# A reciprocal moved to ScalarE, even early slices, held down products and rewritten lists in a macaron block

## Chip, cores, metric

One Trainium2 chip, all 8 of its cores; each core runs the same program on its own 512 tokens. The metric is the device time of the slowest core in microseconds (us). Engines: TensorE (PE for matmuls, PEld for weight loads), VectorE (DVE), ScalarE (ACT), GpSimd (POOL), and SyncE (SP), which issues the DMAs.

## The reference

Input x is 4 sequences of 1024 tokens with D = 512. Three stages follow each other:

```python
x = x + 0.5 * ffn(layernorm(x))     # W x + b, plus a LoRA update by the two best of 8 experts (rank 16 each)
x = x + attn(layernorm(x))
x = x + 0.5 * ffn(layernorm(x))     # the same weights again
...
# attn:
qkv = rms(x) @ w_qkv.T;  q, k, v = split(qkv);  q, k = rms(q), rms(k)
w = exp(k)
y = sigmoid(q) * (cumsum(w * v) / (cumsum(w) + 1e-6))     # along the sequence
u, g = split(y @ w_swiglu.T)                              # 2048 each
out = x + (u * silu(g)) @ w_out.T
```

## The kernel before

Two cores share a sequence. A core works on eight tiles of 128 tokens in stage 1: tiles 0 to 3 are the prefix (the half sequence before its own; zeros, where there is none) and only feed the running sums, tiles 4 to 7 are its own. All matrix products run in fp32r with every operand split into a high part (a copy by ScalarE, `hi`) and a low part (a subtraction by VectorE or GpSimd, `lo`), so that each product is three matmuls: high x high, high x low, low x high.

**Order.** Nothing is scheduled at run time. Each engine follows a written list of `name:tile` entries (`PE_STAGE1`, `DVE_STAGE1`, `ACT_STAGE1`, `POOL_STAGE1`, `SP_STAGE1`, and the `..._TAIL` lists), in that order, and waits on semaphores. An entry that has to wait holds everything behind it on its engine.

**Stage 1 (first FFN, attention).** For each tile: `T1` transposes the normed rows, `AGh`/`AGl` are the LoRA and gate products, `Whh`/`Whl`/`Wlh` the FFN product, `TG`, `WBh`, `WBl` the LoRA part; then `T2` and the K, V, Q products. `ksq`, `kscale`, `kexp` (ScalarE, GpSimd, ScalarE) make w from K, `wv` multiplies by V. For the core's own tiles `TW`, `TWV` and `TE` transpose w, wv and exp(-q); VectorE runs the cumulative sums (`scanw`, `scanv`) and forms the denominator (1 + exp(-q)) x cumsum(w) in `den`; `recipa` and `recipb` invert it in two halves of 256 columns; `ymul` multiplies by the numerator; `yhi` and `ylo` split y. Tile 7, the last, does the final three steps in halves (`ymula`, `yhia`, `yloa` and `...b`). `warm` entries are matmuls on zeros before the first real work.

**Stage 2 (SwiGLU).** 16 slices f of 128 hidden columns, their weights streamed as records of three parts, each split by ScalarE and VectorE two slices ahead. Per slice: gate and up product (24 matmuls), tanh on ScalarE, two multiplies on VectorE, the high copy (ScalarE) and low part (VectorE, `hlo_ready`) of h, then the down product (`pe_down`), which accumulates four token tiles into `bank_o`. `PASSES` takes slices 0 to 9 with all 512 tokens, then slices 10 to 15 with tokens 0 to 255 and again with tokens 256 to 511. The products of slices 0 and 1 begin before y is complete: `early_gate` and `early_up` take three token tiles, and `pe_stage2` adds the fourth when `last_ylo` says so.

**Tail (second FFN).** The same FFN steps for the four own tiles, from `x2` (residual) to `x3` (result) and the store. The steps of tiles 0 and 1 run under passes 16 to 21 (`PE_UNDER`, `DVE_UNDER`, `ACT_UNDER`), the rest in the tail lists.

```python
PASSES = ([(f, ALL) for f in range(SPLIT_F)] + [(f, FRONT) for f in range(SPLIT_F, NF)]
          + [(f, BACK) for f in range(SPLIT_F, NF)])
```

## Time and profile before

| | us |
|---|---|
| runs (median, lowest, highest of 3) | 278.2, 277.78, 278.33 |
| the profiled execution's own time | 277.7 |
| its span, from first to last instruction (slowest core) | 275.9 |
| spans of the eight cores | 275.0 to 275.9 |
| busy TensorE / VectorE / ScalarE / GpSimd | 269.4 / 184.7 / 106.0 / 84.9 |

The profile is of one execution, on its slowest core. The span leaves out 1.8 us of the execution's own time around it. Matmuls overlap in the records: the duration shown of one is longer than the distance to the next. The granted TensorE clock is 0.998 or more of full speed on all cores.

### The profile page before, as it was taken

What the parts mean: (1) busy time and instruction counts of PE and PEld (TensorE: products, weight loads), DVE (VectorE), ACT (ScalarE), POOL (GpSimd) and SP (SyncE); (2) the same over time, 40 slices, a digit from 0 to 9 for tenths busy, and PEclk for the clock granted to TensorE, in tenths of its full rate; (3) what the DMA queues carried; (4) which work ended last, traced back from release to release, by engine and by line L of the source; (5) the groups of instructions that cost most, each with busy time, mean ns of one, the idle gap of its engine ahead of it and who ended that gap; (6) DMA issues with size and microseconds to landing.
All of it is one profiled execution on the core that took longest, in us unless ns stands there. A gap on an engine that the chain in (4) does not pass through costs nothing.

```text
span 275.9 us, 4283 instructions; the slowest of 8 cores (275.0 to 275.9 us)
## 1 busy us (share of the span) xinstructions
PE 269.4 (98%) x1468; PEld 229.3 (83%) x1468; DVE 184.7 (67%) x437; ACT 106.0 (38%) x208; POOL 84.9 (31%) x161
## 2 busy tenths in 40 slices
...
GB/s 162 283 208 114 223 8 125 142 0 4 0 114 0 72 46 1 2 0 114 116 114 115 86 42 103 114 116 114 48 146 148 3 2 0 0 2 0 0 42 114
DMA packets 5925, 21.00 MB, mean 76 GB/s; under 512 B 912, under 2 KB 912, under 8 KB 5904
## 3 DMA queue, kind: packets, MB, share of 16 engines
...
## 4 chain that ended last, share of the span: by engine, by line
PE 65%; DVE 5%; POOL 4%; issue 2%; ACT 1%; POOLq 0%; DVEq 0%; ACTq 0%
PE bank_o L417 5%; PE bank_o L418 5%; PE bank_o L419 5%; PE bank_o L437 4%; PE bank_g L417 3%; PE bank_g L419 3%; PE bank_g L418 3%; PE bank_u L417 3%; PE bank_u L419 3%; PE bank_u L418 3%; PE side_a L419 2%; PE side_a L417 2%; PE side_a L418 2%; PE side_b L419 2%; PE side_b L417 2%
## 5 line engine op out<-in xcount | busy, mean ns | idle before, releaser
L1148 POOL TENSOR_TENSOR skip<-skip,half_bias 128x512 f32<-128x512 f32 x4 | 5.2, 1300 | 117.1 <-DVE body_tok L828 117.1
L804 DVE TENSOR_TENSOR res<-raw,res 128x512 fp32r<-128x512 f32 (+2 forms) x34 | 25.3, 772 | 3.7 <-ACT res L668 3.4
L668 ACT ACTIVATE h_hi<-hid 128x256 fp32r<-128x256 f32 (+1 forms) x22 | 11.3, 516 | 35.9 <-DVE hid L1004 35.9
L668 ACT ACTIVATE res<-raw 128x512 fp32r<-128x512 f32 (+2 forms) x36 | 23.4, 681 | 2.3 <-DMA raw<-resident 1.5
L437 PE MATMUL bank_o<-res,xt_hi 128*128 128x512 f32 x80 | 22.3, 406 | 0.0
L804 DVE TENSOR_TENSOR h_lo<-hid,h_hi 128x256 fp32r<-128x256 f32 (+1 forms) x22 | 12.9, 588 | 12.8 <-ACT h_hi L668 12.8
L998 DVE SCALAR_TENSOR_TENSOR hid<-hid,bank_g 128x256 f32<-128x256 f32 (+1 forms) x14 | 7.2, 515 | 18.0 <-ACT hid L782 18.0
L437 PE MATMUL side_b<-res,xt_hi 128*128 128x512 f32 x64 | 17.8, 402 | 0.0
L437 PE MATMUL bank_u<-res,xt_hi 128*128 128x512 f32 x64 | 17.3, 401 | 0.0
L437 PEld LDWEIGHTS bank_o<-res,xt_hi 128*128 128x128 f32 x80 | 14.1, 188 | 3.4 <-DVE x L929 0.3
L998 DVE SCALAR_TENSOR_TENSOR hid<-hid,side_a 128x512 f32<-128x512 f32 (+1 forms) x8 | 4.7, 587 | 17.4 <-ACT hid L782 17.3
L417 PE MATMUL bank_o<-res,h_hi 128*128 128x512 f32 x40 | 15.8, 395 | 0.0
L419 PE MATMUL bank_o<-res,h_lo 128*128 128x512 f32 x40 | 15.7, 393 | 0.0
L418 PE MATMUL bank_o<-res,h_hi 128*128 128x512 f32 x40 | 15.7, 392 | 0.0
L782 ACT ACTIVATE hid<-bank_g 128x256 f32<-128x256 f32 (+1 forms) x14 | 6.4, 460 | 23.5 <-PE bank_g L419 23.5
L703 ACT ACTIVATE norm<-x,mv 128x512 f32<-128x512 f32 x16 | 11.5, 718 | 8.6 <-DVE mv L824 8.6
L437 PEld LDWEIGHTS bank_u<-res,xt_hi 128*128 128x128 f32 x64 | 11.6, 188 | 2.7 <-issue 0.5
L437 PE MATMUL side_a<-res,xt_hi 128*128 128x512 f32 x48 | 13.4, 403 | 0.0
L437 PEld LDWEIGHTS side_b<-res,xt_hi 128*128 128x128 f32 x64 | 11.5, 189 | 2.2
L822 DVE BATCH_NORM_STATS2 bn<-x 128x6 f32<-128x512 f32 x16 | 11.0, 687 | 3.0 <-DMA x<-x_rows 2.7
L804 DVE TENSOR_TENSOR rec_lo<-raw,rec_hi 128x512 fp32r<-128x512 f32 x18 | 12.7, 730 | 0.3
L417 PE MATMUL bank_g<-y_hi,res 128*128 128x256 f32 (+1 forms) x36 | 11.6, 322 | 0.0
...
## 6 DMA issues: line engine op xcount, KB each, us to landing
...
x<-x_rows SPq DMA_DIRECT2D x8, 256.0 KB, 4.1
...
out_rows<-skip SPq DMA_DIRECT2D x4, 256.0 KB, 2.0
...
body_tok<-resident SPq DMA_DIRECT2D x1, 256.0 KB, 9.4
```

The costliest lines, as they stand in the source:

```text
L417: pe.matmul(acc, st_hi, mv_hi, start=start, stop=False)
L418: pe.matmul(acc, st_hi, mv_lo, start=False, stop=False)
L419: return pe.matmul(acc, st_lo, mv_hi, start=False, stop=stop)
L437: last = pe.matmul(acc, part[:, kt * P:(kt + 1) * P], res[:, weight, o + kt * D:o + (kt + 1) * D], start=kind == "hh" and kt == 0, stop=st ...
L668: act.activation(dst, src, ACT.Copy).then_inc(S[ready], 1)
L703: act.activation(norm[k][:, :], rows, ACT.Identity, bias=mv_of[k][n % 2][:, 0:1], scale=-1.0).then_inc(S[f"norm{k}"], 1)
L782: act.activation(hid[:, toks], hidden_banks(p)[0][:, toks], ACT.Tanh, scale=0.5)\
L804: dve.tensor_tensor(lo, src, f32(hi), ALU.subtract).then_inc(S[ready], 1)
L822: o(dve.bn_stats(bn6[:, :], rows))
L998: dve.scalar_tensor_tensor(out=hid[:, toks], in0=hid[:, toks], scalar=1.0, in1=gate[:, toks], op0=ALU.add, op1=ALU.mult).then_inc(S["gate_ ...
L1148: pool.tensor_tensor(skip[t][:, :], skip[t][:, :], half_bias[:, :], ALU.add).then_inc(S["resid3"], 1)
```

## The change

- The reciprocal of the denominator becomes exp(-ln(d)) on ScalarE (`ln`, `rc`, into a buffer `guess`) and one Newton step on VectorE (`nt`: two passes over the tile; `nta`, `ntb` in halves for tile 7). ScalarE loads the table set that has Ln and Exp at its start and the set that has Exp and Tanh between stage 1 and stage 2.
- The early products take two token tiles and the late ones the other two (`EARLY_TILES`).
- Stage 2 runs all 16 slices with 512 tokens. The down products of slices 10 to 13 do only token tiles 0 and 1 in the loop; those of tiles 2 and 3, and all of slices 14 and 15, stand in the tail list as `dn:4f+t`. Their h is kept in eight further buffers, which share memory with buffers of stage 1.
- The whole second FFN is in the tail lists. Its last tile's product, LoRA part, `x3` and store go in two halves of 256 columns (`Xhh`, `Xhl`, `Xlh`; `WBh:3`/`WBl:3` and `WBh:4`/`WBl:4`; `x3:3` and `x3:4`).
- The stage 1 lists hold the same entries (179 on TensorE) in another order, with the reciprocal's entries replaced on VectorE and added on ScalarE. The bias load moves ahead of x:2 and piece 3 on SP.

The loops of `act_stage2` and `dve_stage2` (not shown) change from passes to slices.

```diff
 PE_STAGE1 = (
-    "warm:0 warm:1 warm:2 warm:3 warm:4 T1:0 warm:5 warm:6 T1:1 warm:7 AGh:0 AGl:0 warm:8 Whha:0 AGh:1 AGl:1  "
...
-    "Klh:4 Qhha:4 TPW:4 Qhhb:4 TPV:4 Qlha:4 Qlhb:4 Qhla:4 Qhlb:4 TW:4 Wlh:5 WBh:5 WBl:5 T1:7 AGh:6 AGl:6  "
...
-    "TE:5 Qhh:6 Qhl:6 T2:7 Qlh:6 Vhh:6 TW:6 Vhl:6 Vlh:6 TE:6 Qhh:7 Khh:7 Khl:7 Klh:7 TWV:6 Qhl:7 Qlh:7 Vhh:7  "
-    "TW:7 Vhl:7 Vlh:7 TE:7 early_gate:0 TWV:7 early_up:0 early_gate:1 early_up:1")
+    "warm:0 warm:1 warm:2 warm:3 warm:4 T1:0 warm:5 T1:1 warm:6 warm:7 AGh:0 AGh:1 AGl:0 warm:8 AGl:1 Whha:0  "
...
+    "Khh:4 Khl:4 Klh:4 Qhha:4 TPW:4 WBh:5 Qhhb:4 WBl:5 TPV:4 Qlha:4 Qlhb:4 AGl:6 TW:4 Qhla:4 Qhlb:4 Vhh:4  "
...
+    "Klh:6 Qhh:6 Qhl:6 T2:7 Qlh:6 Vhh:6 Vhl:6 Vlh:6 TW:6 Khh:7 Khl:7 Klh:7 TE:6 TWV:6 Qhh:7 Qhl:7 Qlh:7 TW:7  "
+    "Vhh:7 Vhl:7 TE:7 Vlh:7 early_gate:0 TWV:7 early_up:0 early_up:1 early_gate:1")
 DVE_STAGE1 = (
...
-    "recipb:5 T2lo:7 scanw:6 wv:6 den:6 recipa:6 recipb:6 scanv:6 ymul:6 scanw:7 wv:7 den:7 recipa:7 scanv:7  "
-    "ymula:7 recipb:7 yloa:7 ymulb:7 ylob:7")
...
+    "rlc:1 x1:6 st2:6 choice:7 gating:7 wv:5 nt:4 TGlo:7 T2lo:6 x1:7 st2:7 scanv:5 den:5 T2lo:7 nt:5 scanw:6  "
+    "wv:6 den:6 scanv:6 nt:6 scanw:7 den:7 ymul:6 wv:7 nta:7 scanv:7 ymula:7 ntb:7 ymulb:7 yloa:7 ylob:7")
 ACT_STAGE1 = (
...
-    "T2hi:6 qsq:5 qexp:5 yhi:4 ksq:6 norm2:7 kexp:6 T2hi:7 skip:7 qsq:6 qexp:6 yhi:5 ksq:7 kexp:7 qsq:7  "
-    "yhi:6 qexp:7 yhia:7 yhib:7")
...
+    "ex:7 norm2:6 T2hi:6 TGhi:7 skip:6 yhi:4 norm2:7 ksq:6 ln:5 T2hi:7 qsq:6 rc:5 kexp:6 qexp:6 ksq:7 ln:6  "
+    "yhi:5 rc:6 kexp:7 qsq:7 skip:7 qexp:7 lna:7 rca:7 lnb:7 yhi:6 rcb:7 yhia:7 yhib:7")
 POOL_STAGE1 = (
-    "rstd1:0 rstd1:1 lo:2 lo:3 bias:0 resid1:0 resid1:1 rstd1:2 resid1:2 rstd1:3 resid1:3 lo:4 rstd2:0  "
...
-    "kscale:2 accw:2 accv:2 rstd1:6 rstd2:3 kscale:3 accw:3 rstd2:4 accv:3 skipab:4 kscale:4 resid1:5  "
...
+    "rstd1:0 rstd1:1 bias:0 lo:2 lo:3 resid1:0 rstd1:2 resid1:1 rstd1:3 lo:4 resid1:2 resid1:3 rstd1:4  "
...
+    "kscale:2 rstd1:5 accw:2 rstd2:4 kscale:3 skipab:4 accv:2 accw:3 accv:3 kscale:4 resid1:5 rstd1:6  "
...
 SP_STAGE1 = (
-    "x:0 x:1 piece:0 piece:1 piece:2 gbias:0 x:2 piece:3 x:3 bias:0 piece:4 piece:5 piece:6 x:4 piece:7  "
-    "piece:8 piece:9 x:5 x:6 rec:0 const:0 rec:1 x:7")
...
-SPLIT_F = NF - PLACES
-ALL, FRONT, BACK = slice(0, BODY), slice(0, BODY // 2), slice(BODY // 2, BODY)
-PASSES = ([(f, ALL) for f in range(SPLIT_F)] + [(f, FRONT) for f in range(SPLIT_F, NF)]
-          + [(f, BACK) for f in range(SPLIT_F, NF)])
-BACK_FROM = NF
+    "x:0 x:1 piece:0 piece:1 piece:2 gbias:0 bias:0 x:2 piece:3 piece:4 x:3 piece:5 piece:6 piece:7 x:4  "
+    "piece:8 piece:9 x:5 x:6 x:7 const:0 rec:0 rec:1")
...
+LATE_F = NF - PLACES
 
 EARLY = 2
-EARLY_TOKS, LATE_TOKS = slice(0, BODY - P), slice(BODY - P, BODY)
+EARLY_TILES = (2, 2)
 
 SPLIT_AHEAD = 2
...
-PE_UNDER = {17: "T:0",
-            18: "T:1 AGh:0 AGl:0",
-            19: "AGh:1 AGl:1",
-            20: "TG:0",
-            21: "Whh:0 TG:1"}
...
 PE_TAIL = (
-    "Whl:0 Wlh:0 WBh:0 WBl:0 T:2 Whh:1 Whh:2 T:3 AGh:2 AGl:2 Whh:3 AGh:3 Whl:1 AGl:3 Wlh:1 TG:2 Whl:2 WBh:1  "
-    "Wlh:2 WBl:1 WBh:2 WBl:2 TG:3 Whl:3 Wlh:3 WBh:3 WBl:3")
+    "dn:56 dn:57 dn:42 dn:60 dn:61 dn:46 dn:50 dn:54 dn:58 dn:62 T:0 dn:43 dn:47 dn:51 T:1 AGh:0 dn:55 AGl:0  "
+    "Whh:0 T:2 AGh:1 AGl:1 dn:59 dn:63 TG:0 Whh:1 Whl:0 Whl:1 AGh:2 AGl:2 Wlh:0 T:3 Whh:2 Whl:2 TG:1 WBh:0  "
+    "AGh:3 AGl:3 Xhh:0 Xhh:1 WBl:0 TG:2 Wlh:1 WBh:1 WBl:1 Wlh:2 WBh:2 WBl:2 TG:3 Xhl:0 Xlh:0 WBh:3 WBl:3  "
+    "Xhl:1 Xlh:1 WBh:4 WBl:4")
...
+        with ExitStack() as stage1:
+            rows8 = [stage1.enter_context(nc.sbuf_tensor(name, [P, D], F32)) for name in (
+                "x0_0", "x0_1", "x0_2", "x0_3", "w_tok", "wv_tok", "w_acc", "wv_acc")]
+        x0, (w_tok, wv_tok, w_acc, wv_acc) = rows8[:4], rows8[4:]
+        late8 = [sb(f"h_late{i}", [P, BODY], F32R) for i in range(8)]
...
+        def y_part(n, half):
+
+            if half is None:
+                return n - PRE, yf[(n - PRE) % 2], guess[:, :]
+            kts = slice(half * KT // 2, (half + 1) * KT // 2)
+            return TPC - 1 + half, by_kt(yf[(n - PRE) % 2])[:, kts, :], by_kt(guess[:, :])[:, kts, :]
...
+        def h_place(f):
+
+            i = 2 + f - LATE_F if LATE_F <= f < LATE_F + 4 else f % 2
+            return h_hi[i], h_lo[i]
...
-                pe.wait_ge(S["yhi_ready"], TPC - 1)
-                pe.wait_ge(S["ylo_ready"], TPC - 1)
...
-                pe_hidden(pe, hidden_banks(p)[0], p, 0, EARLY_TOKS, range(KT))
+                pe_hidden(pe, hidden_banks(p)[0], p, 0, early_toks(p), range(KT))
...
-        def pe_down(pe, p):
-
-            f, toks = PASSES[p]
+        def early_toks(f):
+            return slice(0, EARLY_TILES[f] * P)
+
+        def late_toks(f):
+            return slice(EARLY_TILES[f] * P, BODY)
+
+        def pe_down(pe, f, t):
+
             pe.wait_ge(S["rec_lo_ready"], part_count(f, 2))
-            pe.wait_ge(S["hlo_ready"], p + 1)
+            pe.wait_ge(S["hlo_ready"], f + 1)
             w_hi, w_lo = rec(f, 2, width=D)
-            for t in range(toks.start // P, toks.stop // P):
-                cols = slice(t * P, (t + 1) * P)
-                mm3(pe, bank_o[t][:, :], h_hi[p % 2][:, cols], h_lo[p % 2][:, cols], w_hi, w_lo,
-                    f == 0, f == NF - 1).then_inc(S["out_done"], 1)
+            hi, lo = h_place(f)
+            cols = slice(t * P, (t + 1) * P)
+            last = mm3(pe, bank_o[t][:, :], hi[:, cols], lo[:, cols], w_hi, w_lo, f == 0, f == NF - 1)
+            if f < LATE_F:
+                last.then_inc(S["out_done"], 1)
+            elif f == NF - 1:
+                last.then_inc(S["last_out"], 1)
 
         def pe_stage2(pe):
 
+            pe.wait_ge(S["yhi_ready"], TPC - 1)
+            pe.wait_ge(S["ylo_ready"], TPC - 1)
             pe.wait_ge(S["last_ylo"], 1)
             for p in range(EARLY):
                 for part in range(2):
                     b = hidden_banks(p)[part]
-                    pe_hidden(pe, b, p, part, LATE_TOKS, range(KT // 2))
+                    pe_hidden(pe, b, p, part, late_toks(p), range(KT // 2))
                     pe.wait_ge(S["last_ylo"], 2)
-                    pe_hidden(pe, b, p, part, LATE_TOKS, range(KT // 2, KT))\
+                    pe_hidden(pe, b, p, part, late_toks(p), range(KT // 2, KT))\
                         .then_inc(S[("g_done", "u_done")[part]], 1)
...
+            for f in range(NF):
+                if f >= EARLY:
...
-                    pe.wait_ge(S["h_ready"], read_before(p))
-                    pe_hidden(pe, up, f, 1, toks, range(KT)).then_inc(S["u_done"], 1)
-                if p:
-                    pe_down(pe, p - 1)
-                for name, t in fixed(PE_UNDER.get(p, "")):
-                    pe_stage3(pe, name, t)
-            pe_down(pe, len(PASSES) - 1)
+                    pe.wait_ge(S["h_ready"], f - 1)
+                    pe_hidden(pe, up, f, 1, slice(0, BODY), range(KT)).then_inc(S["u_done"], 1)
+                if 0 < f < NF - 1:
+                    for t in range(TPC if f - 1 < LATE_F else TPC // 2):
+                        pe_down(pe, f - 1, t)
...
+            if name == "dn":
+                pe_down(pe, *divmod(t, TPC))
+                return
+            if name[0] == "X":
+                pe_last_product(pe, name[1:], t)
+                return
+            if t >= TPC - 1 and name[:2] == "WB":
+                pe_last_lora_b(pe, name, t - TPC + 1)
+                return
...
+        LAST_BANKS = bank_o[TPC - 1], side_a
...
+        def pe_last_product(pe, kind, half):
+
+            k, n, (tok, weight) = TAIL[TPC - 1], TILES + TPC - 1, KIND[kind]
+            part = xt(k, n)[tok]
...
+            for kt in range(KT):
+                at = O_W + kt * D + half * D // 2
+                pe.matmul(LAST_BANKS[half][:, 0:D // 2], part[:, kt * P:(kt + 1) * P], res[:, weight, at:at + D // 2],
+                          start=kind == "hh" and kt == 0, stop=False)
...
+            elif name[:2] in ("ln", "rc"):
+                half = "ab".index(name[-1]) if name[2:] else None
+                i, rows, near = y_part(n, half)
+                if name[:2] == "ln":
+                    act.wait_ge(S["den_ready"], m + 1)
+                    if m > 0 and half != 1:
+                        act.wait_ge(S["recip_ready"], i)
+                    act.activation(near, rows, ACT.Ln).then_inc(S["ln_ready"], 1)
+                else:
+                    act.wait_ge(S["ln_ready"], i + 1)
+                    act.activation(near, near, ACT.Exp, scale=-1.0).then_inc(S["guess_ready"], 1)
...
+            elif name in ("nt", "nta", "ntb"):
+
+                i, rows, near = y_part(n, None if name == "nt" else "ab".index(name[-1]))
+                dve.wait_ge(S["guess_ready"], i + 1)
                 dve.wait_ge(S["den_ready"], m + 1)
-                dve.reciprocal(rows, rows).then_inc(S["recip_ready"], 1)
+                dve.scalar_tensor_tensor(out=rows, in0=rows, scalar=-1.0, in1=near, op0=ALU.mult, op1=ALU.mult)\
+                    .then_inc(S["newton_order"], 1)
+                dve.wait_ge(S["newton_order"], i + 1)
+                dve.scalar_tensor_tensor(out=rows, in0=rows, scalar=2.0, in1=near, op0=ALU.add, op1=ALU.mult)\
+                    .then_inc(S["recip_ready"], 1)
...
+        def dve_last_x3(dve, half):
+            k, cols = TAIL[TPC - 1], slice(half * D // 2, (half + 1) * D // 2)
+            rows = skip[TPC - 1][:, cols]
+            dve.wait_ge(S["wb_done1"], TILES + TPC + half)
+            dve.wait_ge(S["resid3"], TPC)
+            dve.scalar_tensor_tensor(out=rows, in0=LAST_BANKS[half][:, 0:D // 2], scalar=scale_of[k][0][:, 1:2],
+                                     in1=rows, op0=ALU.mult, op1=ALU.add).then_inc(S["x3_ready"], 1)
...
-            for t in range(TPC):
+            for t in range(TPC - 1):
                 sp.wait_ge(S["x3_ready"], t + 1)
...
+            for half in range(2):
+                cols = slice(half * D // 2, (half + 1) * D // 2)
+                sp.wait_ge(S["x3_ready"], TPC + half)
+                sp.dma_start(out[(TPC - 1) * P:TPC * P, cols], skip[TPC - 1][:, cols]).then_inc(out_stored, 16)
+            sp.wait_ge(out_stored, 16 * (TPC + 1))
...
+            act.preload_act_table_set("natural_log_exp_and_others")
             for name, n in fixed(ACT_STAGE1):
                 act_stage1(act, name, n)
+            act.preload_act_table_set("exp_and_others")
             act_stage2(act)
```

## Rows read from the trace of the kernel before

**Rows 1.** The page's first line, its part 1, and the engine shares of part 4 (the chain).

```profile
span 275.9 us, 4283 instructions; the slowest of 8 cores (275.0 to 275.9 us)
...
PE 269.4 (98%) x1468; PEld 229.3 (83%) x1468; DVE 184.7 (67%) x437; ACT 106.0 (38%) x208; POOL 84.9 (31%) x161
...
PE 65%; DVE 5%; POOL 4%; issue 2%; ACT 1%; POOLq 0%; DVEq 0%; ACTq 0%
```

**Rows 2.** Waits of TensorE: instruction <- releaser: us in all, times, longest.

```profile
PE side_b L423 <- ACT norm L703: 1.1, 1, 1.1
PE bank_o L423 <- ACT body_tok L756: 0.5, 1, 0.5
PE bank_o L423 <- POOL wv_acc L1126: 0.4, 1, 0.4
```

**Rows 3.** Timeline of TensorE, first products: start, us shown, operation, count [idle before].

```profile
8.80 0.61 PE L507 MATMUL bank_g<-w_acc 128*128 128x128 f32 x4
9.17 0.76 PE L456 MATMUL bank_o<-res,xt_hi 128*128 128x272 f32 x4
```

**Rows 4.** Timeline of TensorE at the hand-over from stage 1 to stage 2.

```profile
120.67 0.34 PE L417 MATMUL side_a<-y_hi,rec_hi 128*128 128x384 f32 x1
...
124.83 0.22 PE L417 MATMUL bank_g<-y_hi,rec_hi 128*128 128x128 f32 x1
...
130.14 0.45 PE L417 MATMUL bank_o<-rec_hi,h_hi 128*128 128x512 f32 x1
```

**Rows 5.** Timeline of TensorE in a whole and in a half pass.

```profile
132.99 0.39 PE L417 MATMUL bank_g<-y_hi,res 128*128 128x512 f32 x1
...
138.56 0.39 PE L417 MATMUL bank_o<-rec_hi,h_hi 128*128 128x512 f32 x1
...
209.28 0.28 PE L417 MATMUL bank_g<-y_hi,rec_hi 128*128 128x256 f32 x1
...
212.10 0.39 PE L417 MATMUL bank_o<-res,h_hi 128*128 128x512 f32 x1
```

**Rows 6.** VectorE by line and form: busy us, mean ns of one.

```profile
L969 DVE RECIPROCAL w_acc<-w_acc 128x256 f32<-128x256 f32 x4 | 6.9, 1736 | 0.1
```

**Rows 7.** Timeline of VectorE, end of stage 1, and a later pass.

```profile
119.01 1.49 DVE L887 TENSOR_TENSOR_SCAN body_tok<-const,carry_wv,bank_o 128x128 f32<-128x128 f32 x4
...
120.74 0.42 DVE L979 TENSOR_TENSOR w_acc<-w_acc,body_tok 128x256 f32<-128x256 f32 x1
...
124.44 1.90 DVE L804 TENSOR_TENSOR res<-raw,res 128x512 fp32r<-128x512 f32 x3
126.95 0.69 DVE L998 SCALAR_TENSOR_TENSOR hid<-hid,bank_g 128x512 f32<-128x512 f32 x1 [0.61 <-ACT hid L782]
...
129.12 0.69 DVE L804 TENSOR_TENSOR h_lo<-hid,h_hi 128x512 fp32r<-128x512 f32 x1 [0.70 <-ACT h_hi L668]
...
138.83 0.69 DVE L1004 TENSOR_TENSOR hid<-hid,bank_u 128x512 f32<-128x512 f32 x1 [0.33 <-PE bank_u L419]
140.22 0.69 DVE L804 TENSOR_TENSOR h_lo<-hid,h_hi 128x512 fp32r<-128x512 f32 x1 [0.70 <-ACT h_hi L668]
```

**Rows 8.** Timeline of ScalarE, its first instruction.

```profile
0.72 1.28 ACT L703 ACT_TABLE_LOAD   x1 [0.72 <-PEq L1257]
```

**Rows 9.** Timeline of ScalarE at the hand-over.

```profile
123.47 0.42 ACT L668 ACTIVATE y_hi<-w_acc 128x256 fp32r<-128x256 f32 x1 [1.85 <-DVE w_acc L979]
123.79 1.66 ACT L668 ACTIVATE res<-raw 128x512 fp32r<-128x512 f32 x3
126.32 0.60 ACT L782 ACTIVATE hid<-bank_g 128x512 f32<-128x512 f32 x1 [0.87 <-PE bank_g L419]
```

**Rows 10.** Timeline of TensorE and VectorE at the end.

```profile
272.30 0.40 PE L479 MATMUL bank_o<-res,gt_lo 128*128 128x512 f32 x1
...
272.73 0.75 DVE L1035 SCALAR_TENSOR_TENSOR skip<-bank_o,scale,skip 128x512 f32<-128x512 f32 x1 [1.29 <-PE bank_o L479]
```

**Rows 11.** DMA issues: KB each, median us from issue to landing.

```profile
out_rows<-skip SPq DMA_DIRECT2D x4, 256.0 KB, 2.0
```

More of the change, by code:

```diff
@@ L190, in build_program @@
         one_half = sb("one_half", [P, 2])
-        x0 = [sb(f"x0_{i}", [P, D]) for i in range(4)]
+        with ExitStack() as stage1:
[3 more added lines that the diff above has]
+        late8 = [sb(f"h_late{i}", [P, BODY], F32R) for i in range(8)]
+        guess = sb("guess", [P, D])
         x1 = sb("x1", [P, D])
@@ L207, in build_program @@
         h_lo = [sb(f"h_lo{i}", [P, BODY], F32R) for i in range(2)]
+        h_hi, h_lo = h_hi + late8[:4], h_lo + late8[4:]
         TAIL = range(3, 3 + TPC)
@@ L364, in rec, with outs, hidden_banks @@
             return rec_hi[f % PLACES][:, cols], rec_lo[f % PLACES][:, cols]
-        def outs(p):
-            return sum((toks.stop - toks.start) // P for _, toks in PASSES[:p + 1])
-        def hidden_banks(p):
-            return (side_a, side_b) if p % 2 and p < BACK_FROM else (bank_g, bank_u)
-        def read_before(p):
-            return p if p > BACK_FROM else p - 1
+        def outs(f):
+            assert f < LATE_F
+            return TPC * (f + 1)
+        def hidden_banks(f):
+            return (side_a, side_b) if f % 2 else (bank_g, bank_u)
+        def h_place(f):
+            i = 2 + f - LATE_F if LATE_F <= f < LATE_F + 4 else f % 2
+            return h_hi[i], h_lo[i]
         def sp_x(sp, n):
@@ L976, in dve_stage1 @@
                 _, _, rows = y_half(n, half)
-                dve.wait_ge(S["recip_ready"], 2 * m + half + 1)
+                dve.wait_ge(S["recip_ready"], m + half + 1)
                 dve.wait_ge(S["cumwv_ready"], TPC)
```

130 lines of the change are left out of this document (66 added, 64 removed), and 41 rows, old and new, of tables (ACT_STAGE1, DVE_STAGE1, PE_STAGE1, POOL_STAGE1).

## The prediction

> **What bounds the kernel now.** I read the page's first line and part 1 first. The profiled execution spans 275.9 us on its slowest core, and TensorE is busy for 98% of it; in the chain that ended last TensorE holds 65% and no other engine more than 5% [rows 1]. A busy TensorE can still be a waiting one, so the second view is the waits of that engine. Of its four waits one lies under the warm-up; the others are one of 1.1 us before the real work begins and two of 0.4 and 0.5 us later [rows 2]. From about 9 us on, when the first AG product starts [rows 3], the kernel is therefore a queue of matmuls with less than 1 us of holes worth naming. Time can be won only by fewer or cheaper matmuls, by those holes, and after the last matmul; it can be lost wherever another engine comes too late for TensorE. What VectorE and ScalarE spend counts only where TensorE waits for them.
>
> The third view is the timeline of TensorE by stretches, for the price of one matmul from start to start. Shown durations overlap, so the price is the distance between two rows divided by the count between them. The next views are the timelines of VectorE and ScalarE at the hand-over from stage 1 to stage 2, and the end.
>
> **Early slices: 3+1 token tiles become 2+2.** Before, each of the four early products (gate and up of f = 0, 1) is 12 matmuls of 384 columns and later 12 of 128. From 120.67 to 124.83 us there are 24 of 384 columns: 0.173 us each. From 124.83 to 130.14 there are 48 of 128: 0.111 each [rows 4]. A step of 256 columns is not in that stretch, but the half passes have it: 24 of them from 209.28 to 212.10, 0.1175 each, where a 512 step takes 5.57/24 = 0.232 [rows 5]. So a 128-column step costs nearly as much as one of 256. Before: 48 x (0.173 + 0.111) = 13.6 us; after: 96 x 0.1175 = 11.3. The term is -2.35 us. The Trainium skill (TensorE: Matmul & The Clock Gate, Back-to-back issue gap) has an isolated gap of N/2.4 + 2.5 ns; by that both cuts cost the same (about 0.22 us a pair, an estimate from that page) and the term would be 0. The 128-column rows at 0.111 contradict it here.
>
> **Stage 2 in whole passes.** Six slices (f = 10 to 15) went through in two halves of 256 columns, 12 x 24 steps; now 6 x 24 steps of 512. By the rows of one half pass that is 33.8 against 33.4 us; if a half step were exactly half of a whole one, no gain. I take -0.2, bounds 0 and -0.4. The down products are as many as before, only moved.
>
> **Held down products and the tail.** The tail's first work depends on f = 15: the last up product must go through the multiply, the high copy and the low part before dn:60. In a whole pass the multiply starts 0.27 us after TensorE has gone on (138.56 to 138.83) and the low part ends at 140.91: 2.35 us in all [rows 5, 7]. In front of dn:60 stand dn:56, 57 and 42, nine steps, 9 x 0.232 = 2.09. The wait is +0.3. After that dn:61, 46, 50, 54, 58 and 62 (4.2 us) hide x2, statistics and norm of tile 0 before T:0 (three passes of 0.7 or less, about 2.3 us), dn:43, 47 and 51 (2.1 us) hide its high and low copies, and 55, 59, 63 and the W products hide the gating. If these covers were gone, each token tile would show its 2 to 3 us. Walking the four tiles on TensorE's and VectorE's lists with those prices I find no other wait above 0.1 us. What was under passes 16 to 21 before moves here with its whole cost, so it is neither saved nor added. The end of the sum's range takes 0 to +1.
>
> **Reciprocal.** Eight RECIPROCALs of 256 columns at 1.74 us leave VectorE, 13.9 us [rows 6]; the Newton step brings 6 passes of 512 and 4 of 256 columns, at 0.69 and 0.42 [rows 7], 5.8 us. ScalarE gets Ln and Exp: 6 of about 0.6 and 4 of 0.42 us, 5.3 us [rows 9]. None of it is on TensorE's path by itself. What counts is tile 7, the last. After its TWV:7 TensorE has three early steps left, 3 x 12 x 0.1175 = 4.2 us, where it had 6.2 (three times 12 x 0.173). VectorE needs from the scan 1.73 (119.01 to 120.74), ymula 0.42, ntb 0.85, ymulb 0.42, yloa 0.42: 3.85 us [rows 7], plus some 0.3 to hear of the transposes and the rest of nta, which stands before scanv. I take +0.3 for waiting on last_ylo, bounds 0 and +1.5.
>
> **The table switch at the hand-over.** The change loads a second table set on ScalarE between yhib:7 and the three high copies of f = 2. Those stand ahead of tanh(0) in ScalarE's queue; behind them wait VectorE's three low parts, which stand ahead of the gate step. The one load in the trace takes 1.28 us [rows 8]. Before, yhib ends at 123.89; the third low part ends at 126.34, 2.45 later; from the gate step's start to the end of h_lo it is 2.86 (126.95 to 129.81) [rows 7, 9], and the first down product started at 130.14 [rows 4] without a wait. After: 1.28 + 2.45 + 2.86 = 6.6 us from yhib's end to the first down product. TensorE starts the late slices when yloa is done, which is when yhib ends, and has 48 x 0.1175 = 5.6 us of them. It waits +1.0. Bounds: 0, if TensorE comes a microsecond later than VectorE, and +2.3, if the switch holds the engine for the length of the load once more; nearest is the one row, which shows 1.28 and nothing beside it, so I take +1.0. The Trainium skill (ScalarE: Activation LUTs, What ACT_TABLE_LOAD costs) states 1.28 us and a drain of 1.38 for every switch. The trace agrees with the first and shows no drain at its one load; with it this term would be +2.4.
>
> **Lists of stage 1.** The same 179 entries for TensorE in another order, so its work is equal; only holes count. The 0.4 before TPV:4 goes, as rstd2:4 no longer stands ahead of accv:3 on GpSimd; the 0.5 before TE:6 goes, as Khh:7, Khl:7 and Klh:7 now stand ahead of it: -0.9 [rows 2]. One more warm entry comes between T1:1 and AGh:0: +0.4 (8.80 to 9.17) [rows 3]. The bias load goes ahead of x:2 and piece 3 in SP's queue and bias:0 ahead of lo:2 and lo:3 on GpSimd, so WBh:0 may wait: +0.2. kexp:7 now stands behind ln:6, yhi:5 and rc:6. From the end of TE:6 TensorE has TWV:6 and Q of tile 7, 4 x 0.111 + 12 x 0.232 = 3.2 us, before TW:7; den:6, three activations and kexp:7 need about 0.27 + 0.7 + 3 x 0.6 + 0.7 = 3.5: +0.3. Together 0.0, bounds -0.9 (holes gone, nothing new) and +2.
>
> **The end.** The last matmul starts at 272.30, x3 runs from 272.73 for 0.75 us, and the store lands 2.0 us after its issue [rows 10, 11]. The last tile now ends in two halves: a 256-column x3 saves 0.3, the shorter last matmul 0.1; of the store half the bytes are left, which is worth between 0 and 1.0, I take 0.2, as most of so short a time is not bytes. -0.6, bounds -0.4 and -1.4.
>
> **Sum.** -2.35 - 0.2 + 0.3 + 0.3 + 1.0 + 0.0 - 0.6 = about -1.5 us. The profiled execution took 277.7 us, 0.5 under the median of the three runs, 278.2; from the median this gives 276.7 us.
>
> **Rivals.** *(a) The hand-over is covered.* VectorE loses 8 us net of work before it; if tile 7's y comes a microsecond ahead of TensorE, the waits of 0.3 and 1.0 vanish: 275.4, and 274.5 if the new small holes of stage 1 (0.9) stay away too. Against it: scanw:6 to ylob:7 follow each other on VectorE almost without room. *(b) The switch holds ScalarE twice as long.* +1.3: 278.0, no change. For it: no row shows a load in the middle of ScalarE's work, and the skill's page on ScalarE has a drain beside the load. Against it: the row of the first load. *(c) Slower: ScalarE's queue at tile 7.* kexp:7 waits behind ln:6, which waits for den:6, which stands behind scanw:6 and wv:6 on VectorE. What den:6 is late, TW:7, scanw:7 and everything to ylob:7 is late, one for one, and TensorE has only 4.2 us of other work there. From 1.5 us of lateness beyond my walk the gain is gone; at 2.5 us the time is 279.2. For it: ten more activations in a queue that runs in order, with a walk that already ends 0.3 late. Against it: VectorE has 8 us less to do. *(d) The 2+2 cut is no cheaper,* if a step costs by its columns alone: +2.35, 279.0. The 128-column and 256-column rows [rows 4, 5] speak against it; it is what the TensorE page's gap would make of it.
>
> **Chances.** Forecast (275.9 to 277.6) 0.47; (a) 0.22; (b) 0.13; (c) 0.15; (d) 0.03. The range reaches into (a) and (c): 274.6 to 278.8; the likeliest case alone spans 275.9 to 277.6. A difference under 0.2% (0.55 us) can't be told from none with this kernel. Faster: the forecast, (a) and a little of (b), 0.70. Same: most of (b) and the mild end of (c), 0.14. Slower: the rest, 0.16.
>
> **What would show it.** Right: early rows of 256 columns 0.117 apart; a second table load between yhib's copy and the copies of f = 2, with TensorE idle for about 1 us before the first bank_o product of stage 2; 0.3 us idle before dn:60 and hardly any after; about 0.4 us less from last matmul to end. Wrong: idle TensorE of more than 1 us in all between 60 and 115 us, a hand-over wait near 0 or above 2, or a tail in which VectorE is waited for.

## The result: 276.18 us against 278.11, ratio 0.9931

Six runs of each on one chip: 276.18 us median (275.13 to 276.90) after, 278.11 (277.78 to 278.33) before; ratio 0.9931, 95% interval 0.9907 to 0.9956. The prediction was 276.7 (274.6 to 278.8).

The page of the kernel after: its first line, the busy times, the chain by engine [rows 1].

```profile
span 274.8 us, 4029 instructions; the slowest of 8 cores (272.3 to 274.8 us)
...
PE 267.4 (97%) x1339; PEld 223.5 (81%) x1339; DVE 170.7 (62%) x422; ACT 109.8 (40%) x207; POOL 84.7 (31%) x161
...
PE 90%; DVE 3%; DMA 2%; ACT 2%; issue 1%; POOL 0%; SPq 0%; POOLq 0%; DVEq 0%
```

The first line already says half of what was not foreseen: the slowest core ends 2 us behind most of the others. Spans and mean granted clock of two cores of that execution:

```profile
core 0: 274.8 us, clock 0.994
...
core 4: 272.5 us, clock 1.000
```

So two cores are read here: core 4, an ordinary one, and core 0. TensorE's waits on core 0 (in all, times, longest); core 4 has the second, and 0.3 in the third, but not the first:

```profile
PE side_b L420 <- ACT norm L747: 2.1, 1, 2.1
...
PE bank_o L414 <- DVE h_lo L859: 1.1, 2, 0.8
PE bank_o L420 <- ACT body_tok L800: 0.2, 1, 0.2
```

Of the waits of before [rows 2] the one for wv_acc (TPV:4) is gone; the one for body_tok stands ahead of another transpose (TE:7); the one for h_lo is new.

Timeline of TensorE on core 4: end of the warm-up, first AG product, early slices, late slices, first down product, the last step ahead of dn:60 and dn:60, last matmul.

```profile
8.19 1.06 PE L504 MATMUL bank_g<-w_acc 128*128 128x128 f32 x8
9.01 0.76 PE L453 MATMUL bank_o<-res,xt_hi 128*128 128x272 f32 x4
...
112.78 0.66 PE L420 MATMUL bank_o<-const,body_tok 128*128 128x128 f32 x4 [0.25 <-ACT body_tok L800]
...
114.22 0.28 PE L414 MATMUL bank_g<-y_hi,rec_hi 128*128 128x256 f32 x1
...
120.31 0.31 PE L414 MATMUL bank_g<-y_hi,rec_hi 128*128 128x256 f32 x1
...
125.87 0.28 PE L416 MATMUL side_b<-y_hi,rec_lo 128*128 128x256 f32 x1
126.97 0.47 PE L414 MATMUL bank_o<-rec_hi,h_hi 128*128 128x512 f32 x1 [0.81 <-DVE h_lo L859]
...
239.88 0.40 PE L416 MATMUL bank_o<-res,h_late 128*128 128x512 f32 x1
240.53 0.47 PE L414 MATMUL bank_o<-res,h_hi 128*128 128x512 f32 x1 [0.24 <-DVE h_lo L859]
...
269.52 0.28 PE L708 MATMUL side_a<-res,gt_lo 128*128 128x256 f32 x1
```

From 125.87 to 126.97 are 1.10 us where a step takes 0.117: a wait of 0.98. From 239.88 to 240.53 are 0.65 where a step takes 0.23: a wait of 0.41. These places in all eight cores (each time is the median of the eight, in us from the start of the span):

| place | before | after | stretch before | after | change | predicted |
|---|---|---|---|---|---|---|
| first AG product | 8.74 | 9.36 | 8.74 | 9.36 | +0.62 | +0.4 |
| first early slice | 115.32 | 114.44 | 106.58 | 105.08 | -1.50 | -0.4 |
| first late slice | 124.16 | 120.51 | 8.84 | 6.07 | -2.77 | -2.36 |
| first down product | 129.47 | 127.19 | 5.31 | 6.68 | +1.37 | +1.31 |
| last matmul | 271.63 | 269.74 | 142.16 | 142.55 | +0.39 | +0.1 |
| end | 275.27 | 272.72 | 3.64 | 2.98 | -0.66 | -0.6 |

The predicted column sorts the terms by stretch (the lists' bias, TW:7 and two holes are the second row; the 2.35 are -2.66 ahead of the first late slice and +0.31 behind it; the +0.3 for last_ylo stands ahead of it too, the +1.0 of the table load behind it). The median core gains 2.55 us, more than predicted. The time follows the slowest core: it stands 0.6 above the median core before (22 runs on another chip) and 1.2 after (the six runs), and what lies between the longest span and the device time is 1.79 before and 2.08 after. 2.55 - 0.6 - 0.3 = 1.65; the two medians differ by 1.93, and on that other chip the kernel before has 277.85.

The kernels below ran on four other chips, each beside the kernel before on the same one. Three runs of the kernel before, of 300 to 312 us with a mean clock of 0.82 to 0.88 on some cores, are left out of ratios and counts, and on the chip of whole_end, before_k7_first and after_again, which grants several cores a clock near 0.99 under every kernel, single cores at 0.998 or more are read.

### The profile page after: what moved, and what is told of

Its sections match the earlier page's. It is cut to its first block, busy times and chain, and to the rows that moved or that the text cites. A ratio compares the mean times of both kernels' runs of the same rounds, so it can differ in the third digit from the quotient of the medians.

```text
span 274.8 us, 4029 instructions; the slowest of 8 cores (272.3 to 274.8 us)
## 1 busy us (share of the span) xinstructions
PE 267.4 (97%) x1339; PEld 223.5 (81%) x1339; DVE 170.7 (62%) x422; ACT 109.8 (40%) x207; POOL 84.7 (31%) x161
## 4 chain that ended last, share of the span: by engine, by line
PE 90%; DVE 3%; DMA 2%; ACT 2%; issue 1%; POOL 0%; SPq 0%; POOLq 0%; DVEq 0%
PE bank_o L434 9%; PE bank_u L434 8%; PE side_b L434 7%; PE side_a L434 6%; PE bank_o L414 5%; PE bank_o L416 5%; PE bank_o L415 5%; PE bank_o L420 3%; PE bank_g L414 3%; PE bank_g L416 3%; PE bank_g L415 3%; PE side_a L414 2%; PE side_b L416 2%; PE bank_u L414 2%; PE side_b L414 2%; PE side_a L416 2%
## 5 line engine op out<-in xcount | busy, mean ns | idle before, releaser
L1117 POOL TENSOR_SCALAR ve<-mv 128x1 f32<-128x1 f32 x12 | 2.9, 244 | 132.6 <-DVE mv L879 132.1
L434 PE MATMUL bank_o<-res,xt_hi 128*128 128x512 f32 x72 | 19.2, 400 | 0.0
L1058 DVE SCALAR_TENSOR_TENSOR hid<-hid,side_a 128x512 f32<-128x512 f32 x8 | 5.5, 688 | 21.6 <-ACT hid L837 21.5
L1058 DVE SCALAR_TENSOR_TENSOR hid<-hid,bank_g 128x512 f32<-128x512 f32 x8 | 5.5, 687 | 19.8 <-ACT hid L837 19.8
L712 ACT ACTIVATE h_hi<-hid 128x512 fp32r<-128x512 f32 x12 | 7.6, 632 | 24.6 <-DVE hid L1064 24.6
L837 ACT ACTIVATE hid<-side_a 128x512 f32<-128x512 f32 x8 | 4.8, 599 | 23.0 <-PE side_a L416 22.7
L859 DVE TENSOR_TENSOR h_lo<-hid,h_hi 128x512 fp32r<-128x512 f32 x12 | 8.3, 693 | 8.4 <-ACT h_hi L712 8.4
L837 ACT ACTIVATE hid<-bank_g 128x512 f32<-128x512 f32 x8 | 4.8, 596 | 20.9 <-PE bank_g L416 20.9
L414 PE MATMUL bank_o<-res,h_hi 128*128 128x512 f32 x32 | 12.7, 398 | 0.2 <-DVE h_lo L859 0.2
L416 PE MATMUL bank_o<-res,h_lo 128*128 128x512 f32 x32 | 12.6, 393 | 0.0
L415 PE MATMUL bank_o<-res,h_hi 128*128 128x512 f32 x32 | 12.5, 392 | 0.0
```

The lines of the kernel that those rows point to most:

```text
L414: pe.matmul(acc, st_hi, mv_hi, start=start, stop=False)
L415: pe.matmul(acc, st_hi, mv_lo, start=False, stop=False)
L416: return pe.matmul(acc, st_lo, mv_hi, start=False, stop=stop)
L434: last = pe.matmul(acc, part[:, kt * P:(kt + 1) * P], res[:, weight, o + kt * D:o + (kt + 1) * D], start=kind == "hh" and kt == 0, stop=st ...
L712: act.activation(dst, src, ACT.Copy).then_inc(S[ready], 1)
L837: act.activation(hid[:, :], hidden_banks(f)[0][:, :], ACT.Tanh, scale=0.5)\
```

## The hand-over, and the clock at the start

ScalarE of the kernel after, core 4 [rows 8, 9]: yhib, second table load, copies of f = 2, first tanh.

```profile
119.82 0.42 ACT L712 ACTIVATE y_hi<-w_acc 128x256 fp32r<-128x256 f32 x1 [0.84 <-DVE w_acc L1039]
120.25 1.28 ACT L1260 ACT_TABLE_LOAD   x1
121.55 1.68 ACT L712 ACTIVATE res<-raw 128x512 fp32r<-128x512 f32 x3
123.13 0.58 ACT L837 ACTIVATE hid<-bank_g 128x512 f32<-128x512 f32 x1
```

VectorE of it, core 4 [rows 7, 10]: ymulb, yloa, gate step and low part of f = 0; the second half of the last x3.

```profile
119.36 0.43 DVE L1039 TENSOR_TENSOR w_acc<-w_acc,body_tok 128x256 f32<-128x256 f32 x1
119.70 0.42 DVE L859 TENSOR_TENSOR y_lo<-w_acc,y_hi 128x256 fp32r<-128x256 f32 x1
...
124.03 0.68 DVE L1058 SCALAR_TENSOR_TENSOR hid<-hid,bank_g 128x512 f32<-128x512 f32 x1
...
126.13 0.69 DVE L859 TENSOR_TENSOR h_lo<-hid,h_hi 128x512 fp32r<-128x512 f32 x1 [0.70 <-ACT h_hi L712]
...
269.84 0.48 DVE L1105 SCALAR_TENSOR_TENSOR skip<-side_a,scale,skip 128x256 f32<-128x256 f32 x1 [0.81 <-PE side_a L708]
```

yloa ends at 120.12, 0.2 before TensorE wants it (120.31): no wait for tile 7's y, but no room either. The load takes 1.28 us and the next copy starts 0.02 later. The Trainium skill (ScalarE: Activation LUTs, What ACT_TABLE_LOAD costs) has a drain of 1.38 beside the load; this switch in the middle of ScalarE's work shows none, and the measurement decides.

The start of core 0, TensorE after the first transpose group [rows 3]: warm-up entry 5, T1:1, entries 6 and 7, first AG product.

```profile
6.11 0.61 PE L504 MATMUL bank_g<-w_acc 128*128 128x128 f32 x4
8.84 1.00 PE L420 MATMUL side_b<-const,norm 128*128 128x128 f32 x4 [2.12 <-ACT norm L747]
9.63 1.92 PE L504 MATMUL bank_g<-w_acc 128*128 128x128 f32 x8
11.20 0.57 PE L453 MATMUL bank_o<-res,xt_hi 128*128 128x272 f32 x1
```

Busy time of TensorE, granted clock (PEclk), DMA share and GB/s by stretch on core 0:

```profile
7.00:8.00 1.00, 0.00 (x0) 1.00 1.04 311
...
9.00:12.00 3.00, 3.00 (x15) 0.50 0.93 252
12.00:14.00 2.00, 2.00 (x18) 0.90 1.02 332
```

T1:1 needs the norm of tile 1, which stands behind ScalarE's copy of the first weight piece in ScalarE's queue. That copy starts 1.15 us later than on core 4 (7.52 against 6.37), as it waits for the piece; T1:1 waited 2.12 us, and from 9 to about 12.4 us the granted clock was 0.50, the level of 1.2 GHz. The eight warm-up matmuls took 1.92 us instead of 1.06; from T1:1 to the first AG product are 2.36 us instead of 1.31. Entry 6, which the change put behind T1:1, had shortened that pause by nearly half a microsecond before.

## Experiments

**Early cut alone.** The kernel before with the 2+2 cut:

```diff
-EARLY_TOKS, LATE_TOKS = slice(0, BODY - P), slice(BODY - P, BODY)
+EARLY_TOKS, LATE_TOKS = slice(0, BODY - 2 * P), slice(BODY - 2 * P, BODY)
```

> The kernel before with one edit: the early slices are cut 2+2 tiles instead of 3+1. Theory of the step price with the y chain: early steps 0.1175 apart, 2.35 us less TensorE work, but tile 7's y and the first tanh stand where they stood, so TensorE waits for last_ylo (about 1.0 and 0.5 us) and the gain is 0.6 to 1.0: 277.3. Rival (terms add up, as in the prediction's sum): 275.8. Rival (a step costs by its columns alone): no change, 278.1, early steps of 256 columns a good 0.14 apart.

Measured 276.99 us against 277.94, ratio 0.9976 (0.9965 to 0.9987). TensorE at the late slices of core 1: the last early step, then twice a wait for yloa and ylob.

```profile
121.63 0.28 PE L419 MATMUL side_b<-y_hi,rec_lo 128*128 128x256 f32 x1
122.75 0.39 PE L417 MATMUL bank_g<-y_hi,rec_hi 128*128 128x256 f32 x1 [0.84 <-DVE y_lo L804]
...
123.99 0.38 PE L417 MATMUL bank_g<-y_hi,rec_hi 128*128 128x256 f32 x1 [0.26 <-DVE y_lo L804]
```

The steps are 0.117 apart, as priced, but the cut alone brings less than half of its 2.35 us (0.95 in the time, 0.68 on the median core of the profiled execution): tile 7's y, made with RECIPROCAL, comes too late for it.

**The cut undone in the changed kernel.**

```diff
-EARLY_TILES = (2, 2)
+EARLY_TILES = (3, 3)
-    ... TE:7 Vlh:7 early_gate:0 TWV:7 early_up:0 ...
+    ... TE:7 Vlh:7 TWV:7 early_gate:0 early_up:0 ...
```

> The changed kernel with the early slices cut 3+1 tiles again, and TWV:7 ahead of the first of them, since that slice now has to wait for tile 6. Theory: 384-column steps 0.173 apart and 128-column steps 0.111 apart cost 2.35 us more than 96 of 256 columns, and the first early slice waits 1.5 to 2 us for the low part of tile 6, which GpSimd ends some 3 us after TE:7; first down product 4 us later than in the changed kernel, time 280 (279.5 to 280.5). Rival: a step costs by its columns; then only the wait for tile 6 is lost: 277.8 to 278.

Measured 280.51 against 277.90, ratio 1.0131 (1.0078 to 1.0184). On core 4, whose clock stays at 1.000, first early slice to first down product are 130.97 - 117.26 = 13.71 us; in the changed kernel 126.97 - 114.22 = 12.75, of which 0.98 is the hand-over's wait and 0.44 TWV:7, so 11.33: the cut is worth 2.38. The first early slice comes 3 us later. TensorE on core 1, TWV:7 and the first early slice:

```profile
115.45 0.65 PE L420 MATMUL bank_o<-const,wv_tok 128*128 128x128 f32 x4 [1.17 <-DVE wv_tok L1000]
117.41 0.41 PE L414 MATMUL bank_g<-y_hi,rec_hi 128*128 128x384 f32 x1 [1.30 <-issue]
```

and its clock behind that (same columns as above):

```profile
118.00:119.00 1.00, 1.00 (x6) 0.55 0.09 16
119.00:121.00 2.00, 2.00 (x8) 0.50 0.00 0
121.00:123.00 2.00, 2.00 (x12) 0.87 0.00 0
```

Behind the two waits the clock falls on this and three other cores. On three more, cores 0, 4 and 6, the same two waits leave it at 1.00 (on core 2 it fell at the start), so the waits alone do not decide it. The 2.38 is read on a core at full clock; part of the 280.51 is the low clock. So 2+2 has a second use that the prediction did not see: it needs only tiles 4 and 5 early, and TensorE is spared these waits.

**RECIPROCAL back on VectorE.** Ln, Exp and the second table set go from ScalarE:

```diff
-                dve.scalar_tensor_tensor(out=rows, in0=rows, scalar=-1.0, in1=near, ...)
-                dve.scalar_tensor_tensor(out=rows, in0=rows, scalar=2.0, in1=near, ...)
+                dve.reciprocal(rows, rows).then_inc(S["recip_ready"], 1)
```

> The changed kernel with RECIPROCAL on VectorE in place of Ln, Exp and the Newton step (one of 512 columns for tiles 4 to 6, two of 256 for tile 7); ScalarE has one table set only and no second load. All else as changed. Theory: VectorE's chain at tile 7 decides; two passes more of 1.74 for tile 6 and 0.9 twice for tile 7 make yloa some 3 us later, TensorE waits that long for it at the late early-slices and wins back 1.0 at the first down product; time 278 (277.5 to 279). Rival: the reciprocal is beside the path, and what is left is the table load that goes: 275.2.

Measured 278.23 against 277.94, ratio 1.0003 (0.9985 to 1.0021); 276.4 to 277.0 in the four of twelve runs in which no core has a clock of 0.994. VectorE on core 6: the reciprocals of tile 6 and of tile 7's halves, then yloa and ylob.

```profile
110.21 3.35 DVE L1024 RECIPROCAL body_tok<-body_tok 128x512 f32<-128x512 f32 x1
...
117.08 1.74 DVE L1024 RECIPROCAL w_acc<-w_acc 128x256 f32<-128x256 f32 x1
...
120.82 1.74 DVE L1024 RECIPROCAL w_acc<-w_acc 128x256 f32<-128x256 f32 x1
...
122.94 0.99 DVE L859 TENSOR_TENSOR y_lo<-w_acc,y_hi 128x256 fp32r<-128x256 f32 x2
```

TensorE on core 6 at TE:7, TWV:7 and the first late slice:

```profile
113.55 0.66 PE L420 MATMUL bank_o<-const,body_tok 128*128 128x128 f32 x4 [0.30 <-ACT body_tok L800]
...
117.22 0.66 PE L420 MATMUL bank_o<-const,wv_tok 128*128 128x128 f32 x4 [0.66 <-DVE wv_tok L1000]
...
123.50 0.36 PE L414 MATMUL bank_g<-y_hi,rec_hi 128*128 128x256 f32 x1 [1.39 <-DVE y_lo L859]
```

On the median core yloa ends 2.6 us later than with the Newton step (122.97 against 120.34), and TensorE waits for it. The first early slice comes about where the changed kernel has it (114.59 against 114.44; 115.32 before), so the new lists keep most of their gain with the old chain. The first late slice comes at 123.12 instead of 120.51: these waits eat the whole 2.35 of the cut. The first down product comes at 128.85 instead of 127.19; the hand-over's wait is gone with the load, as foreseen. The median core ends at 274.29, between 272.72 in the changed kernel and 275.27 before: of its gain of 2.55 us 1.57 hang on the cheaper reciprocal and 0.98 do not. That the median time equals that of the kernel before comes from the low clock on top of this: a core at 0.994 shows in 8 of the 12 runs. Where in those runs the clock fell is not known.

**One list move alone.** The kernel before with K of tile 7 ahead of TE:6:

```diff
-    ... Vlh:6 TE:6 Qhh:7 Khh:7 Khl:7 Klh:7 TWV:6 ...
+    ... Vlh:6 Khh:7 Khl:7 Klh:7 TE:6 Qhh:7 TWV:6 ...
```

> The kernel before with one edit: Khh:7, Khl:7 and Klh:7 stand ahead of TE:6 in TensorE's list, as in the change. Theory: the hole of 0.69 us ahead of TE:6 goes and nothing takes its place, so from the first AG product to the first early slice it is 105.7 instead of 106.4 us. Rival: the exponential of Q tile 6, or what hangs on the later TE:6, comes back as a wait at TWV:6 or at the early slices; then the stretch stays at 106.2 or more.

One run. On core 1 (clock 0.999) the stretch is 107.24 us, as the rival has it, but the wait comes back at a place that neither named, TE:7. TensorE at TE:7 and ScalarE ahead of it:

```profile
115.83 0.66 PE L423 MATMUL bank_o<-const,body_tok 128*128 128x128 f32 x4 [1.31 <-ACT body_tok L756]
```

```profile
114.57 0.63 ACT L668 ACTIVATE y_hi<-body_tok 128x512 fp32r<-128x512 f32 x1 [2.55 <-DVE body_tok L973]
115.11 0.67 ACT L756 ACTIVATE body_tok<-side_a,q_r 128x512 f32<-128x512 f32 x1
```

The hole of 0.69 is gone, but TE:6 is later, and behind it den:6, two RECIPROCALs, tile 6's y and its copy, which stands ahead of qexp:7 in ScalarE's queue: 1.31 us of wait at TE:7. The change has the same move together with the Newton step and qexp:7 ahead of yhi:6. The Newton step is not needed for it: recip_vector has the move, that order and RECIPROCAL, and waits only 0.30 us at TE:7. That the order is what does it is argued from this chain; other entries differ too, and it was not tried alone.

**Table load moved** behind rcb:7, into idle time:

```diff
-    ... yhi:6 rcb:7 yhia:7 yhib:7")
+    ... yhi:6 rcb:7 switch:7 yhia:7 yhib:7")
-            act.preload_act_table_set("exp_and_others")
             act_stage2(act)
```

> The changed kernel with the second table load moved on ScalarE from behind yhib:7 to behind rcb:7, where ScalarE stands idle for 2.3 us; exp and copy are in both table sets. Theory: the load of 1.28 us delays the three high copies of f = 2, the first tanh and the first down product; moved, it costs nothing, and TensorE's wait of 1.0 us ahead of the first down product of stage 2 falls to 0.0 to 0.1; time 275.2. Rival: the wait comes from tile 7's y (ymulb, yhib, ylob), which ends at the same place; then it stays at 0.7 or more and the time at 276.2.

Measured 274.17 against 277.94, ratio 0.9865 (0.9847 to 0.9884). ScalarE on core 5: rcb:7, load, yhia:

```profile
116.50 0.40 ACT L814 ACTIVATE guess<-guess 128x256 f32<-128x256 f32 x1
116.92 1.28 ACT L821 ACT_TABLE_LOAD   x1
119.19 0.42 ACT L712 ACTIVATE y_hi<-w_acc 128x256 fp32r<-128x256 f32 x1 [0.99 <-DVE w_acc L1041]
```

The last late step and the first down product are 0.12 apart (median core): the 0.98 were the load. The time is a further 1 us lower than expected: over the runs the median core gains 1.27 us (272.75 to 271.48), and in these four runs no core has the low clock. Yet the start is that of the changed kernel. TensorE on core 5, T1:1 and warm-up entries 6 and 7:

```profile
8.75 0.66 PE L420 MATMUL side_b<-const,norm 128*128 128x128 f32 x4 [2.12 <-ACT norm L747]
9.24 1.06 PE L504 MATMUL bank_g<-w_acc 128*128 128x128 f32 x8
```

The pause is as long as on core 0 above, but the eight matmuls behind it take 1.06 us: the clock stayed up.

**Warm-up entry.** The entry ahead of T1:1 again in the changed kernel (shown), and, the other way round, behind it in the kernel before:

```diff
-    ... T1:0 warm:5 T1:1 warm:6 warm:7 AGh:0 ...
+    ... T1:0 warm:5 warm:6 T1:1 warm:7 AGh:0 ...
```

> The changed kernel with one edit: the warm-up entry 6 stands ahead of the second transpose group again (T1:0, warm 5, warm 6, T1:1, warm 7, first AG product), as before the change. Theory: with the entry behind that group TensorE stands still 0.4 to 0.5 us longer ahead of it, and the first AG product follows 1.3 us after the group instead of 0.86; on a core whose first weight piece lands late the pause passes 2 us, the granted clock is 0.5 for the next microsecond, and that core is 2 us behind. So all cores start 0.4 us sooner, no core shows a clock of 0.994 any more, and the time is 275.0 (0.9 to 1.3 under the changed kernel's 276.2). Rival: the late core comes from the order of the loads (bias ahead of x:2), which is untouched; then only the 0.4 is won, single cores stay 1.5 to 2 us above the others in half of the runs, and the time is 275.8. The output is the reference's.

> The kernel before with one edit: the warm-up entry 6 moved behind the second transpose group, as the change has it. Theory: the first AG product starts 0.4 us later on every core, and on cores whose first weight piece is late the pause ahead of T1:1 grows to about 2 us, the granted clock falls to its lower level for some microseconds and the core shows a mean clock of 0.994 and a span 1.5 to 2 us over the others; that happens in about half of the runs. Time 278.4 in runs without such a core, 279.3 to 280 in runs with one, where the kernel before has neither. Rival: the low clock comes from the changed order of loads; then no core shows it here and the time is 278.3.

warm_back: 274.96 against 277.94, ratio 0.9898 (0.9881 to 0.9915); T1:1 to first AG product 0.86 us on all cores, and no core at 0.994, as expected. Over the runs the median core gains 0.45 us (272.75 to 272.3).

before_warm_late: 277.99 against 277.90, ratio 1.0017 (0.9999 to 1.0034). Ten runs take 277.67 to 278.54, and two, in which cores show 0.994, 279.71 and 280.27; those cores' spans are 277.9 to 278.5 beside 275.2 to 276.4. Such cores were expected in half of the runs.

A core at 0.994 shows in these runs:

| entry | kernel | runs with such a core |
|---|---|---|
| behind T1:1 | changed kernel | 3 of 6 |
| behind T1:1 | before_warm_late | 2 of 12 |
| behind T1:1 | switch_early | 0 of 4 |
| ahead of T1:1 | kernel before | 1 of 45 |
| ahead of T1:1 | before_2p2 | 0 of 12 |
| ahead of T1:1 | warm_back, best, best2, best_whole | 0 of 19 |

The runs of the chip with many low clocks are left out, and so are recip_vector and early_3p1, which have other long waits between 113 and 123 us. In all, such a core shows in 5 of 22 runs with the entry behind T1:1 and in 1 of 76 with it ahead, so it goes with the place of the entry. That the place alone brings it about is likely but not shown: in the kernel before that rests on 2 runs of 12 against 1 of 45, and only the mean clock of these runs is known, not where it fell. Why the changed kernel has such cores oftener is open; the order of the loads was not tried. Nor does the entry ahead keep every pause short: core 1 of best waits 2.07 us for T1:1, at full clock.

**The last tile in halves,** undone in the changed kernel and in the best one (one product, one x3, one store for tile 3):

```diff
-    "AGh:3 AGl:3 Xhh:0 Xhh:1 WBl:0 ... Xhl:0 Xlh:0 WBh:3 WBl:3 Xhl:1 Xlh:1 WBh:4 WBl:4")
+    "AGh:3 AGl:3 Whh:3 WBl:0 ... Whl:3 Wlh:3 WBh:3 WBl:3")
```

> The changed kernel with the last token tile whole again: one W product, one LoRA product, one x3 of 512 columns and one store of 256 KB for tile 3, as before the change. Theory: from the start of the last matmul to the end 3.65 us instead of 3.02 (matmul 0.12, x3 0.3, store 0.2 more), nothing before it moves by more than 0.1. Rival: the halves cost TensorE as much as they save at the end; then the stretch from the last up product to the last matmul is 0.3 or more shorter here.

> The kernel of the three edits (warm-up entry 6 ahead of T1:1, second table load behind rcb:7, dn:46 ahead of dn:60), with the last token tile whole instead of in two halves. Open was whether the halves pay in device time: they shorten the end by 0.66 us and lengthen the products ahead of it by 0.19, and what lies around the longest span is 1.8 us in kernels with one store for the last tile or without a table load between the stages, 2.0 in the others. Theory: the two last stores cost the 0.2 around the span, so the halves are worth 0.27: 273.5, 1.8 around the span. Rival: the 0.2 belong to the second table set; then 2.0 stay around the span and the time is 273.75.

whole_end, one run: last matmul to end 3.68 us instead of 3.02 (medians of eight cores), last down product to last matmul 15.78 instead of 15.97, between the two expectations (at most 0.1 and at least 0.3 shorter); the halves gain 0.5 in the span. best_whole: 273.87 against 278.04, ratio 0.9851 (0.9834 to 0.9869), 1.83 around the span, so the 0.2 go with the halves, though recip_vector has halves and also 1.83: their cause stays open. With halves the time is 273.27 (best, on another chip), 0.6 less; the span's 0.5 less that 0.2 would be 0.3. The intervals of the two ratios overlap, so the halves are likely worth having, but by little.

**The changed kernel again, and the best one.** best joins the moved load, the entry ahead of T1:1, and

```diff
-    "dn:56 dn:57 dn:42 dn:60 dn:61 dn:46 dn:50 ...
+    "dn:56 dn:57 dn:42 dn:46 dn:60 dn:61 dn:50 ...
```

> The changed kernel once more, beside the others of this chip. Expected: 275.2 to 275.8 in runs in which no core shows a clock of 0.994, 276.5 to 276.9 in those with one, and such a core in a third to a half of the runs; median core 272.7.

> The changed kernel with three edits: warm-up entry 6 ahead of T1:1 again, the second table load behind rcb:7, and dn:46 ahead of dn:60 in the tail's list. Theory: start 0.4 us sooner and no core at 0.994; hand-over wait of 1.0 us gone; the wait of 0.41 us ahead of dn:60 gone (dn:46 takes 0.70) and none in its place, since norm of tile 0 moves 0.3 us and T:0 had over 1 us to spare. Median core 271.0, time 273.3. Rival: what is left of the hand-over or the tail's covers is too thin, and one of the waits comes back elsewhere: 273.7 or more.

> As the kernel of the three edits, but with both warm-up entries 6 and 7 ahead of T1:1. Theory: the first AG product then starts when the high copy of tile 0 is there, 0.5 us behind T1:1 instead of 0.86, and half of that is given back to the second weight piece that is not there yet: 0.2 us better than with one entry, 273.1. Rival: the next loads set the pace of the start, and the whole 0.36 shows up as a wait ahead of the first W product: no difference.

after_again: 277.23 against 279.89, ratio 0.9916 (0.9888 to 0.9945), on the chip with many low clocks, so its expected times could not be tried; the undisturbed cores of its profiled execution have 272.9 to 273.2. best: 273.27 against 277.90, ratio 0.9830 (0.9817 to 0.9842), median core 270.84. The waits of its core 4:

```profile
PE side_b L420 <- ACT norm L747: 0.6, 1, 0.6
PE bank_o L420 <- ACT body_tok L800: 0.2, 1, 0.2
```

None for h_lo is left; the stretch from the last hidden product to the last down product is 15.24 us instead of 15.75. best2: 273.22, ratio 0.9839 (0.9827 to 0.9852): its median core ends 0.19 sooner (270.65), but the time is the same.

## Why the prediction came out, step by step

- **2+2 cut, -2.35:** shown, 2.38. Rival (d) falls. The isolated gap that the Trainium skill states (TensorE: Matmul & The Clock Gate, Back-to-back issue gap), by which the cut saves nothing, does not fit this kernel's rows: 0.111 us at 128 columns, 0.1175 at 256. But the term is not worth this by itself; alone it brought 0.7 to 0.95.
- **Whole passes, -0.2; wait ahead of dn:60, +0.3:** the wait is 0.41. The stretch grew 0.39, of which 0.41 is that wait and 0.19 the halves; the rest, -0.2, is put down to the whole passes, which were not tried alone. No other tail wait.
- **Reciprocal, "None of it is on TensorE's path by itself":** the step that failed as reasoning. The walk made tile 7 0.3 late; it came 0.2 early, so the term was 0. The sum charged the exchange 1.3 us (0.3 of waiting, 1.0 for the load) and credited it with nothing. But with RECIPROCAL in its place, and the load gone, the median core ends 1.57 us later. What the sum left out: it gave the cut its full worth without asking whether it would have it with the old chain. It would not, as TensorE then waits some 2.4 us for tile 7's y. The lists would, for the most part: the first early slice comes only 0.15 us later.
- **Table switch, +1.0:** shown, 0.98, by moving the load alone. Rivals (a), for this wait, and (b) fall.
- **Lists, 0.0:** mis-sized. Start and stage 1 together gave -0.9 on the median core. Both named holes went (-1.2 from start to start); WBh:0 and TW:7, priced at 0.2 and 0.3, never waited, so rival (c) did not come; a new 0.4 ahead of TE:7 was not foreseen. The warm-up entry cost its 0.4. That leaves some -0.5 in no single wait of note, which is not explained.
- **End, -0.6:** 0.66, with 0.19 paid for it in the products and 0.2 around the span.
- **Missing:** the slowest of eight cores. The sum was made on one core's execution. The entry behind T1:1 costs 0.4 on every core, but on one with a late first weight piece it cost 2 us, by the pause and the low clock behind it. That took back 0.6 of the 2.55.

So the forecast lies close because two errors are opposite: 1.0 us of gain too little for the median core, 0.9 us of loss left out for the slowest core and the surroundings of the span. That they nearly cancel is luck.
